# Plain float32 keys, values and scores, score tiles paired on 64-row halves of the array, and another order of the loads, in an attention and expert kernel on eight cores

## The chip, the cores and the metric

One Trainium2 chip, all eight of its cores. Each core computes 64 of the 512 tokens, and no core talks to another. The time is in device microseconds (us), of the slowest core. A core has TensorE (PE in the profile; PEld is its weight load), VectorE (DVE), ScalarE (ACT), GpSimd (POOL) and SyncE (SP), each with an instruction stream of its own that runs strictly in order. They meet only at semaphores. Transfers are issued from the streams of SP and ACT and carried by 16 DMA engines per core.

## What is computed

The reference, cut to what matters (the linear layers of q and of the output are quantised to 8 bits by row, keys and values are not):

```python
def attn(x, cond, mask, ...):                # C = 256, 16 heads of D = 16, 512 rows of cond
    q = w8a8_linear(x, wq, bq)               # dynamic 8-bit quantisation of x and wq
    k = cond @ wk.T + bk
    v = cond @ wv.T + bv
    scores = einsum('bhnd,bhld->bhnl', q, k) * inv_sqrt_d + mask[:, None]
    o = einsum('bhnl,bhld->bhnd', softmax(scores, -1), v)
    return w8a8_linear(o, wo, bo)
x = x + attn(layernorm(x), ctx, mask, ...)
x = x + ffn(layernorm(x), ...)   # router over 32 experts, top 8 cut at 0.8, silu(g) * u, down
```

## The kernel before

Everything is written by hand: the order of the instructions on each engine is the order of the code, each cross-engine dependence is a semaphore.

**Tiles.** The 64 tokens of a core are two groups (`GROUPS`) of T = 32. A score tile is 128 rows (4 heads of 32 tokens) by 512 keys, so there are 8 tiles, 4 per group. The PSUM is eight banks of 512 float32; score tile t goes to `SCORE_BANKS[t]`, tiles 4 to 7 reuse banks 0 and 1.

**Loads.** SP issues in this order: x, the two halves of ctx (by key position), wq, bqk, wv, wo, mask twice (one per group), bv, bo, x_dup twice, gate, then the expert weights: `gu_sb` in four transfers of 1.5 MB and `dn_sb` in two (L239 to L258). ACT issues only wk (L337). mask and x_dup are wanted four times over, on each quarter of the partitions: `to_broadcast([DUP, T, L])`, with DUP = 4 as the outermost size (L248, L252).

**Front.** PE runs ten filler products, then the key projection (`key_proj(c, m)`, L791, plain float32, 256 columns a time, c is the half of the channels and m that of the keys). DVE normalises x, quantises it and then wq (L463 to L469, both halves in place); PE transposes the quantised wq (`transposes`, L810), ACT copies it out as bfloat16 (L360), PE multiplies for q (L837). q is scaled and biased, then split into a float32r high and a low part (L499 to L508), as are the keys (`key_hi` on ACT L353, `key_lo` on DVE L494), ctx (`ctx_hi` on ACT L347, `ctx_lo` on POOL L303) and wv (`wv_hi` L349, `wv_lo` L489). POOL spreads each part of q over the heads with a mask, eight operations (L313).

**Scores and values.** `scores(t)` (L853) is three float32r products (high by high, high by low, low by high) of 512 columns. `value_proj(l)` (L803) is six products of 256 columns. Then per tile: `add_mask` on DVE (L517, sum and row extreme), `exponent` on ACT (L371), `transpose_probs` on PE (L862), a copy out on DVE or ACT (L527, L376), `values` on PE (L875). The quantised heads of group 0 are projected (L905), and `centre` (L582) gives `xc`, which PE transposes (L911).

**Experts.** `expand(g, j, u)` (L930) multiplies by the gate (u = 0) and up (u = 1) weights of step j, `contract(g, j)` (L946) by the down weights `dn_sb[:, j]`; these wait for the loads `ld_gu[j][u]` and `ld_dn[j]`. The quantising of wo (DVE L463, POOL L307, PE L810, ACT L411) is done ahead of the scores.

## Time and profile before

| | us |
| --- | --- |
| median of 3 runs | 66.98 |
| lowest and highest run | 66.89, 67.62 |
| profiled execution, span of its slowest core (core 1) | 66.5 |
| spans of the eight cores | 64.1 to 66.5 |
| PE busy on core 1 | 53.5 (80%) |
| DVE, ACT, POOL busy on core 1 | 40.6, 25.4, 14.1 |
| bytes loaded per core | 12.31 MB, mean 185 GB/s over the span |

The profiled execution has no time apart from its span; the median of the runs is 0.5 us over it. The span runs from the first to the last instruction of a core. A busy share is a mean over stages that have different limits: what bounds a stage is read from the wait that ends last in it. Since the metric is the slowest core, and the cores differ by 2.4 us, what bounds each of the cores is of interest.

### The profile page before, as it was taken

Reading aid. Unit: us, or ns where it says so; the run is one execution under the profiler, and the core shown is the slowest. Engines: PE = TensorE matmul, PEld = TensorE weight load, DVE = VectorE, ACT = ScalarE, POOL = GpSimd, SP = SyncE. Lnnn points to the kernel's source line nnn. Section 1 sums busy time; section 2 is a strip of 40 time slices with the busy share of each in tenths; the row PEclk is TensorE's granted clock in tenths of the full one; section 3 lists DMA queues with packets and bytes.
Section 4 is the critical chain, followed back from the end, with each engine's and each line's share of the span. In section 5 each row is a group of like instructions: output and inputs, shape, how many; then the busy total and the mean of one; then the engine's idle time right before and its main releaser. Section 6 shows DMA issues by size and latency. Waiting matters only on the chain.

```text
span 66.5 us, 1506 instructions; the slowest of 8 cores (64.1 to 66.5 us)
## 1 busy us (share of the span) xinstructions
PE 53.5 (80%) x555; PEld 32.6 (49%) x555; DVE 40.6 (61%) x150; ACT 25.4 (38%) x55; POOL 14.1 (21%) x38
## 2 busy tenths in 40 slices
PE   2997900079999999999939899489999999699930
PEld 0333600075889899786827555023443646243410
DVE  1027408991374799798915898961998469952030
ACT  2608534003442494655893505005213350322030
POOL 4500006905079997000001000000400000000000
PEclk9999999655579999999999999999999999999999
DMA  0577986378999999999999999962000000000000
GB/s 0 188 149 191 271 218 193 115 164 220 285 322 355 399 384 377 325 266 332 291 300 295 325 288 320 362 273 118 17 0 0 0 15 0 0 20 0 0 0 20
DMA packets 3270, 12.31 MB, mean 185 GB/s; under 512 B 576, under 2 KB 1728, under 8 KB 2496
## 3 DMA queue, kind: packets, MB, share of 16 engines
q1 hardware_dynamic: 3120, 11.96, 57.7%
q10 hardware_dynamic: 144, 0.26, 1.1%
q8 instruction: 4, 0.07, 0.4%
q14 instruction: 2, 0.02, 0.1%
HBM read 12.16 MB, written 0.07 MB: 184 GB/s over the span
## 4 chain that ended last, share of the span: by engine, by line
PE 64%; DMA 11%; DVE 11%; issue 6%; SPq 3%; ACT 1%; DVEq 0%; ACTq 0%
PE ps L930 14%; DMA wq_sb<-in_wq 11%; PE ps L946 9%; PE ps L853 8%; PE ps L791 5%; PE ps L862 5%; PE ps L803 4%; DVE wq_sb L469 3%; PE ps L938 3%; PE ps L875 2%; PE ps L810 2%; SPq L242 2%; PE ps L891 2%; PE ps L918 2%; PE ps L911 1%
## 5 line engine op out<-in xcount | busy, mean ns | idle before, releaser
L930 PE MATMUL ps<-gu_sb,xc_t 128*32 128x384 f32 x128 | 12.7, 490 | 1.2 <-issue 1.2
L930 PEld LDWEIGHTS ps<-gu_sb,xc_t 128*32 128x32 f32 x128 | 4.2, 109 | 5.9 <-issue 5.4
L946 PE MATMUL ps<-dn_sb,hid_t 128*32 128x256 f32 x96 | 6.6, 384 | 0.1
L371 ACT ACTIVATE prob<-neg_s,neg_max 128x512 f32<-128x512 f32 x8 | 5.8, 722 | 2.4 <-DVE neg_max L517 2.4
L517 DVE CUSTOM_DVE_ANT_0 neg_s<-ps,mask_sb 128x512 f32<-128x512 f32 x8 | 5.4, 690 | 1.8 <-PE ps L853 1.8
L791 PE MATMUL ps<-ctx_sb,wk_sb 128*128 128x256 f32 x16 | 5.9, 517 | 0.5 <-DMA ctx_sb<-in_ctx 0.5
L862 PE MATMUL ps<-ident,prob 128*128 128x128 f32 x32 | 5.0, 277 | 1.1 <-issue 1.1
L786 PE MATMUL ps<-fill 128*128 128x512 bf16 x11 | 4.8, 602 | 1.2 <-DVE fill L471 1.2
L810 PE MATMUL ps<-ident,wq_sb 128*128 128x128 f32 x4 | 1.1, 434 | 5.3 <-DVE wq_sb L469 5.3
L791 PEld LDWEIGHTS ps<-ctx_sb,wk_sb 128*128 128x128 f32 x16 | 3.9, 262 | 1.8 <-issue 1.3
L376 ACT COPY p_t<-ps 128x512 f32<-128x512 f32 x6 | 3.5, 583 | 3.1 <-PE ps L862 3.1
L862 PEld LDWEIGHTS ps<-ident,prob 128*128 128x128 f32 x32 | 3.7, 140 | 1.9 <-issue 1.5
L400 ACT COPY hid_t<-ps 128x384 f32<-128x384 f32 x4 | 1.9, 479 | 5.7 <-PE ps L938 5.7
L946 PEld LDWEIGHTS ps<-dn_sb,hid_t 128*32 128x32 f32 x96 | 2.7, 109 | 2.7 <-issue 2.0
L696 DVE TENSOR_TENSOR hid<-weighed,ps 128x384 f32<-128x384 f32 x4 | 2.2, 551 | 2.7 <-PE ps L930 2.6
L396 ACT ACTIVATE tanh<-ps,half_rstd 128x384 f32<-128x384 f32 x4 | 2.3, 580 | 3.6 <-PE ps L930 3.6
L853 PE MATMUL ps<-key_hi,q_head_hi 128*128 128x512 f32 x8 | 3.6, 446 | 0.0
L331 POOL TENSOR_TENSOR weighed<-gated,weight 128x384 f32<-128x384 f32 x1 | 0.8, 827 | 12.3 <-DVE gated L681 12.3
L810 PEld LDWEIGHTS ps<-ident,wq_sb 128*128 128x128 f32 x4 | 0.7, 216 | 5.5 <-DVE wq_sb L469 5.5
L702 DVE TENSOR_TENSOR y_sb<-ps,x 32x128 f32<-32x128 f32 x4 | 1.0, 274 | 3.8 <-PE ps L955 3.8
L853 PE MATMUL ps<-key_hi,q_head_lo 128*128 128x512 f32 x8 | 3.1, 393 | 0.0
L853 PE MATMUL ps<-key_lo,q_head_hi 128*128 128x512 f32 x8 | 3.1, 392 | 0.0
(151 smaller groups left out, 106.8 us busy)
## 6 DMA issues: line engine op xcount, KB each, us to landing
gu_sb<-in_gu SPq DMA_DIRECT2D x4, 1536.0 KB, 16.8
dn_sb<-in_down SPq DMA_DIRECT2D x2, 1536.0 KB, 29.4
ctx_sb<-in_ctx SPq DMA_DIRECT2D x2, 256.0 KB, 5.4
mask_sb<-in_mask SPq DMA_DIRECT2D x2, 256.0 KB
wk_sb<-in_wk ACTq DMA_DIRECT2D x1, 256.0 KB, 3.5
wq_sb<-in_wq SPq DMA_DIRECT2D x1, 256.0 KB, 7.5
wv_sb<-in_wv SPq DMA_DIRECT2D x1, 256.0 KB, 6.9
wo_sb<-in_wo SPq DMA_DIRECT2D x1, 256.0 KB, 7.7
```

What stands on the lines that cost most here:

```text
L371: a.activation(prob[:, t % RING, :], neg_s[:, t % RING, :], ACT.Exp, bias=neg_max[:, t:t + 1], scale=-1.0, accum_out=p_sum[:, t:t + 1]).th ...
L376: a.copy(p_t[:, t, :], bank(PT_BANKS[t % 2])).then_inc(s["pt_act"], 1)
L396: a.activation(tanh[:, j, :], bank(GATE_BANKS[j], W), ACT.Tanh, scale=half_rstd[:, g:g + 1]).then_inc(s["tanh"], 1)
L517: v.tensor_tensor_reduce(neg_s[:, t % RING, :], bank(SCORE_BANKS[t]), mask_sb[:, t // TILES, :], -1.0, BIG, ALU.add, ALU.min, neg_max[:, t ...
L786: mm(bank(i, FILL), fill[:, 0:P], fill[:], start=True, stop=True)
L791: ins = mm(ps[:, c, cut], wk_sb[:, k, c * P:(c + 1) * P], ctx_sb[:, k, cut], start=(k == 0), stop=(k == CK - 1))
L803: ins = mm(ps[:, 2 + l // 2, (l % 2) * C:(l % 2 + 1) * C], rows[:, k, l * P:(l + 1) * P], weights[:, k, :], start=(n == 0), stop=(n == len ...
L810: ins = nc.tensor.transpose(out[:, k, t * P:(t + 1) * P], src[:, t, k * P:(k + 1) * P], eye)
L853: ins = mm(bank(SCORE_BANKS[t]), q_head[:, g, heads, :].rearrange("p h t -> p (h t)"), keys[:, c, :], start=(n == 0), stop=(n == len(produ ...
L862: ins = nc.tensor.transpose(ps[:, PT_BANKS[t % 2], l * P:(l + 1) * P], prob[:, t % RING, l * P:(l + 1) * P], ident[:])
L930: ins = mm(ps[quarter(q), (UP_BANKS if u else GATE_BANKS)[j], 0:W], xc_t[:, g, k, quarter(q)], gu_sb[:, j, u, k, q, :], start=(k == 0), st ...
L946: ins = mm(ps[quarter(q), Y_BANKS[g], 0:C], hid_t[:, g * STEPS + j, t * P + q * T:t * P + (q + 1) * T], dn_sb[:, j, t, q, :], start=(j == ...
```

## The change

Keys, values, ctx, wv and q are kept as plain float32. A score tile becomes one product (its four heads of 16 channels take 64 rows, so the contraction is over those rows only), and two tiles of a pair stand on the upper and the lower 64 rows of the array, each with its own bank (`tile_position=(r * ROWS, 0)`). Channel c of the keys is projected over all 512 columns at once, and ctx is loaded by channel chunk k. The second half of wq is quantised on ACT, and its transpose is copied out half by ACT and half by DVE. Group 0 of the spread q is made on DVE, group 1 on POOL. The work on wo moves behind the first six score tiles. x, wq, bqk, wv, wo and gate are issued by ACT, wk and ctx by SP; mask and x_dup are four transfers each, one per quarter of the partitions. There are 8 fillers at the start, not 10.

```diff
         def _(sp):
-            sp.dma_start(x_sb[:], x).then_inc(ld["x"], 16)
-            for m in range(2):
-                cut = slice(m * L // 2, (m + 1) * L // 2)
-                sp.dma_start(ctx_sb[:, :, cut], ctx[:, :, cut]).then_inc(ld[f"ctx{m}"], 16)
-            sp.dma_start(wq_sb[:], wq).then_inc(ld["wq"], 16)
-            sp.dma_start(bqk_sb[:], bqk).then_inc(ld["bqk"], 16)
-            sp.dma_start(wv_sb[:], wv).then_inc(ld["wv"], 16)
-            sp.dma_start(wo_sb[:], wo).then_inc(ld["wo"], 16)
-            for g in range(GROUPS):
-                sp.dma_start(mask_sb[:, g, :], mask[g * T:(g + 1) * T, :].unsqueeze(0).to_broadcast([DUP, T, L])).then_inc(ld["mask"], 16)
+            by_token = lambda ap: ap.rearrange("(g t) n -> t g n", g=GROUPS)
+            sp.dma_start(wk_sb[:], wk).then_inc(ld["wk"], 16)
+            for k in range(CK):
+                sp.dma_start(ctx_sb[:, k, :], ctx[:, k, :]).then_inc(ld[f"ctx{k}"], 16)
+            for q in range(DUP):
+                sp.dma_start(mask_sb[quarter(q)], by_token(mask)).then_inc(ld["mask"], 16)
             sp.dma_start(bv_sb[:], bv.partition_broadcast(P)).then_inc(ld["bv"], 16)
+            for q in range(DUP):
+                sp.dma_start(x_dup[quarter(q)], by_token(x)).then_inc(ld["x_dup"], 16)
             sp.dma_start(bo_sb[:], bo.partition_broadcast(P)).then_inc(ld["bo"], 16)
-            for g in range(GROUPS):
-                sp.dma_start(x_dup[:, g, :], x[g * T:(g + 1) * T, :].unsqueeze(0).to_broadcast([DUP, T, C])).then_inc(ld["x_dup"], 16)
-            sp.dma_start(gate_sb[:], gate).then_inc(ld["gate"], 16)
...
         def _(pool):
-            for m in range(2):
-                cut = slice(m * L // 2, (m + 1) * L // 2)
-                pool.wait_ge(s["ctx_hi"], m + 1)
-                g.tensor_tensor(ctx_lo[:, :, cut], ctx_sb[:, :, cut], ctx_hi[:, :, cut], ALU.subtract).then_inc(s["ctx_lo"], 1)
+            for c in range(CK):
+                pool.wait_ge(s["q_mul"], c + 1)
+                g.tensor_scalar(q_f[:, c, :], q_mul[:, c, T:2 * T], bq_scaled[:, c:c + 1], None, ALU.add).then_inc(s["q_f"], 1)
+                pool.wait_ge(s["q_f"], c + 1)
+                g.tensor_tensor(q_head[:, 1, c], q_f[:, c, :].unsqueeze(1).to_broadcast([P, HT, T]),
+                                pair_mask[:].unsqueeze(2).to_broadcast([P, HT, T]), ALU.mult).then_inc(s["q_head_pool"], 1)
...
         def _(act):
-            act.dma_start(wk_sb[:], wk).then_inc(ld["wk"], 16)
+            act.dma_start(x_sb[:], x).then_inc(ld["x"], 16)
+            act.dma_start(wq_sb[:], wq).then_inc(ld["wq"], 16)
             act.wait_ge(s["c_small"], 1)
             a.activation(act_warm[:, 0:1], eps[:], ACT.Sqrt)
+            act.dma_start(bqk_sb[:], bqk).then_inc(ld["bqk"], 16)
+            act.dma_start(wv_sb[:], wv).then_inc(ld["wv"], 16)
+            act.dma_start(wo_sb[:], wo).then_inc(ld["wo"], 16)
...
+            act.dma_start(gate_sb[:], gate).then_inc(ld["gate"], 16)
...
+            act.wait_ge(s["wq_rs"], 1)
+            a.activation(wq_sb[:, 1, :], wq_sb[:, 1, :], ACT.Identity, bias=pos_round[:], scale=wq_rscale[:, 1:2]).then_inc(s["wqq_act"], 1)
...
-            keep_clock(3, 10)
+            keep_clock(3, 8)
...
-            def scores(t):
...
-                products = ((q_head_hi, key_hi), (q_head_hi, key_lo), (q_head_lo, key_hi))
-                for n, (q_head, keys) in enumerate(products):
-                    ins = mm(bank(SCORE_BANKS[t]), q_head[:, g, heads, :].rearrange("p h t -> p (h t)"), keys[:, c, :],
-                             start=(n == 0), stop=(n == len(products) - 1))
-                ins.then_inc(s["score"], 1)
+            def scores(g, c):
...
+                for r in range(PAIRS):
+                    t = g * TILES + c * PAIRS + r
+                    if SCORE_BANKS[t] in SCORE_BANKS[:t]:
+                        pe.wait_ge(s["sm"], max(b for b in range(t) if SCORE_BANKS[b] == SCORE_BANKS[t]) + 1)
+                    own = slice(r * ROWS, (r + 1) * ROWS)
+                    mm(bank(SCORE_BANKS[t]), q_head[own, g, c].rearrange("p h t -> p (h t)"), key[own, c, :],
+                       start=True, stop=True, tile_position=(r * ROWS, 0)).then_inc(s["score"], 1)
```

On PE, from the fillers to the first scores, the stream was (fill is the filler, xn the normalised x, x_diag the scales of x; 12 products of the split values follow, then the transposes of wo and the scores):

```order
L791 MATMUL ps<-ctx_sb,wk_sb 128x256 [waits ld_ctx0,ld_wk]
L791 MATMUL ps<-ctx_sb,wk_sb 128x256 x3
L823 MATMUL ps<-ident,xn 128x64 [waits s_xq,s_c_ident]
L823 MATMUL ps<-ident,xn 128x64
L810 MATMUL ps<-ident,wq_sb 128x128 [waits s_wqq]
L810 MATMUL ps<-ident,wq_sb 128x128 x3
L791 MATMUL ps<-ctx_sb,wk_sb 128x256 [waits ld_ctx1]
L791 MATMUL ps<-ctx_sb,wk_sb 128x256
L832 MATMUL ps<-x_diag,ones 128x64 [waits s_x_diag,s_c_ones]
L837 MATMUL ps<-xq_t,wqq_t 128x64 [waits s_xq_t,s_wqq_t]
L837 MATMUL ps<-xq_t,wqq_t 128x64 x3
L791 MATMUL ps<-ctx_sb,wk_sb 128x256 x2
```

and is now:

```order
L799 MATMUL ps<-x_diag,ones 128x64 [waits s_x_diag,s_c_ones]
L768 MATMUL ps<-ctx_sb,wk_sb 128x512 [waits ld_ctx1]
L768 MATMUL ps<-ctx_sb,wk_sb 128x512
L782 MATMUL ps<-ident,wq_sb 128x128 [waits s_wqq_act,s_wqq_dve]
L782 MATMUL ps<-ident,wq_sb 128x128 x3
L775 MATMUL ps<-wv_sb,ctx_sb 128x256 [waits ld_wv]
L775 MATMUL ps<-wv_sb,ctx_sb 128x256
L814 MATMUL ps<-xq_t,wqq_t 128x64 [waits s_xq_t,s_x_scale_all,s_wqq_t1,s_wqq_t0]
L814 MATMUL ps<-xq_t,wqq_t 128x64 x3
L775 MATMUL ps<-wv_sb,ctx_sb 128x256 x2
L831 MATMUL ps<-key,q_head 128x512 [waits s_key,s_q_head]
L831 MATMUL ps<-key,q_head 128x512
```

The transposes of wq moved behind the whole key projection, the values stand in between, and the first scores come after two of the four value projections; the transposes of wo are gone from here.

On DVE, from q to the first quantised heads, the stream was:

```order
L517 ISA neg_s,neg_max<-ps,mask_sb 128x512 [waits s_score]
L517 ISA neg_max 128x1
L522 TENSOR_TENSOR val<-ps,bv_sb 128x512 [waits s_v_mm]
L527 COPY p_t<-ps 128x512 [waits s_pt_mm] x2
L522 TENSOR_TENSOR val<-ps,bv_sb 128x512 [waits s_v_mm]
L517 ISA neg_s,neg_max<-ps,mask_sb 128x512 [waits s_expd,s_score]
L517 ISA neg_max 128x1
L715 TENSOR_REDUCE parity<-head_mask 128x2 [waits s_c_heads]
L717 COPY tok_eye<-ident 32x128 x4
L517 ISA neg_s,neg_max<-ps,mask_sb 128x512 [waits s_expd,s_score]
L517 ISA neg_max 128x1
L536 TENSOR_SCALAR o_odd<-ps,parity 128x64 [waits s_c_parity,s_pv]
```

and is now (the work on wo, three operations, now stands behind the sixth mask):

```order
L507 COPY p_t<-ps 128x512 [waits s_pt_mm]
L497 ISA neg_s,neg_max<-ps,mask_sb 128x512 [waits s_score]
L497 ISA neg_max 128x1
L507 COPY p_t<-ps 128x512 [waits s_pt_mm]
L502 TENSOR_TENSOR val<-ps,bv_sb 128x512 [waits s_v_mm,ld_bv]
L502 TENSOR_TENSOR val<-ps,bv_sb 128x512 [waits s_v_mm]
L497 ISA neg_s,neg_max<-ps,mask_sb 128x512 [waits s_expd,s_score]
L497 ISA neg_max 128x1
L497 ISA neg_s,neg_max<-ps,mask_sb 128x512 [waits s_expd,s_score]
L497 ISA neg_max 128x1
L449 TENSOR_REDUCE wo_amax<-wo_sb 128x2 [waits ld_wo]
L445 TENSOR_SCALAR wo_scale<-wo_amax 128x2 [waits s_dve_step]
```

The first copy of transposed probabilities (L507) now stands ahead of the fourth mask, so that mask waits for a transpose.

On SP, the issues were:

```order
L242 DMA ctx_sb<-in_ctx 128x2x256 x2
L243 DMA wq_sb<-in_wq 128x512
L244 DMA bqk_sb<-in_bqk 128x4
L245 DMA wv_sb<-in_wv 128x512
L246 DMA wo_sb<-in_wo 128x512
L248 DMA mask_sb<-in_mask 128x1x512 x2
L249 DMA bv_sb<-in_bv 128x256
L250 DMA bo_sb<-in_bo 128x256
L252 DMA x_dup<-in_x 128x1x256 x2
L253 DMA gate_sb<-in_gate 128x64
L256 DMA gu_sb<-in_gu 128x3072 x4
L258 DMA dn_sb<-in_down 128x3072 x2
```

and are now:

```order
L234 DMA wk_sb<-in_wk 128x512
L236 DMA ctx_sb<-in_ctx 128x512 x2
L238 DMA mask_sb<-in_mask 32x2x512 x4
L239 DMA bv_sb<-in_bv 128x256
L241 DMA x_dup<-in_x 32x2x256 x4
L242 DMA bo_sb<-in_bo 128x256
L245 DMA gu_sb<-in_gu 128x3072 x4
L247 DMA dn_sb<-in_down 128x3072 x2
```

gate has left SP, and each transfer of mask and x_dup now has 32 as its outermost size, where L248 and L252 have 4.

## Rows read from the trace of the kernel before

**Rows 1.** Page of core 1: head, and clock in 40 slices of 1.66 us.

```profile
span 66.5 us, 1506 instructions; the slowest of 8 cores (64.1 to 66.5 us)
...
PEclk9999999655579999999999999999999999999999
```

**Rows 2.** Core 6, chain that ended last: start us, us, what.

```profile
18.72 31.28 DMA dn_sb<-in_down
```

**Rows 3.** Core 1, chain that ended last: start us, us, what.

```profile
2.70 7.46 DMA wq_sb<-in_wq
...
21.12 2.76 PE ps L853 x12
...
37.09 0.44 PE ps L911 x2
...
42.28 1.24 issue
...
50.60 1.00 PE ps L946 x16
```

**Rows 4.** Core 6, windows: length, busy us by engine, clock, DMA share, GB/s.

```profile
13.00:17.00 4.00, 4.00 (x21) 3.00 (x21) 1.68 (x8) 1.92 (x4) 1.00 (x3) 0.74 0.26 99
```

**Rows 5.** Core 2, windows, columns as in rows 4.

```profile
2.00:10.00 8.00, 5.21 (x19) 2.58 (x17) 4.36 (x14) 4.58 (x9) 2.39 (x11) 1.00 0.83 230
...
18.00:40.00 22.00, 19.98 (x278) 14.67 (x280) 18.38 (x76) 11.69 (x28) 5.96 (x12) 1.00 1.00 331
```

**Rows 6.** Core 6, timeline of SP's issues: start us, us, what.

```profile
9.26 5.86 SPq L253 DMA_DIRECT2D gate_sb<-in_gate  x1
15.15 2.96 SPq L256 DMA_DIRECT2D gu_sb<-in_gu  x4
```

**Rows 7.** Core 1, timeline of PE: start us, us, what, idle before.

```profile
1.24 4.38 PE L786 MATMUL ps<-fill 128*128 128x512 bf16 x10 [1.24 <-DVE fill L471]
6.08 1.97 PE L791 MATMUL ps<-ctx_sb,wk_sb 128*128 128x256 f32 x8 [0.47 <-DMA ctx_sb<-in_ctx]
7.98 0.34 PE L823 MATMUL ps<-ident,xn 64*128 64x64 f32 x2
...
14.57 1.91 PE L791 MATMUL ps<-ctx_sb,wk_sb 128*128 128x256 f32 x4
```

**Rows 8.** Core 1, timeline of ACT, the second half of ctx.

```profile
8.42 0.62 ACT L347 CAST ctx_hi<-ctx_sb 128x512 fp32r<-128x512 f32 x1 [0.91 <-DMA ctx_sb<-in_ctx]
```

**Rows 9.** Core 4, windows, columns as in rows 4.

```profile
8.60:10.50 1.90, 1.90 (x6) 1.05 (x4) 1.47 (x4) 0.40 (x2) 1.19 (x5) 0.50 0.88 159
...
15.00:16.00 1.00, 1.00 (x8) 0.74 (x8) 0.00 (x0) 0.24 (x2) 0.01 (x1) 0.79 0.26 100
```

**Rows 10.** Core 4, timeline of PE, the first key projection.

```profile
7.67 2.85 PE L791 MATMUL ps<-ctx_sb,wk_sb 128*128 128x256 f32 x8 [2.17 <-DMA ctx_sb<-in_ctx]
```

**Rows 11.** Core 2, timeline of DVE, the first mask.

```profile
18.73 0.69 DVE L517 CUSTOM_DVE_ANT_0 neg_s<-ps,mask_sb 128x512 f32<-128x512 f32 x1 [0.93 <-PE ps L853]
```

**Rows 12.** Core 2, timeline of PE, the projection and the transposes of xc.

```profile
31.05 0.38 PE L905 MATMUL ps<-woq_t,oq_t 128*128 128x256 bf16 x2 [0.31 <-ACT oq_t L381]
...
33.00 0.44 PE L911 MATMUL ps<-ident,xc 128*128 128x128 f32 x2 [0.19 <-DVE xc L582]
```

**Rows 13.** Core 1, groups of instructions by form: busy us, mean ns, idle before.

```profile
L411 ACT ACTIVATE woq_t<-ps,neg_round 128x512 bf16<-128x512 f32 x1 | 0.7, 687 | 1.2 <-PE ps L810 1.2
...
L810 PE MATMUL ps<-ident,wo_sb 128*128 128x128 f32 x4 | 0.6, 272 | 0.0
```

**Rows 14.** Core 1, timeline of DVE.

```profile
14.14 0.67 DVE L463 TENSOR_REDUCE wo_amax<-wo_sb 128x2 f32<-128x512 f32 x1
...
22.00 0.69 DVE L517 CUSTOM_DVE_ANT_0 neg_s<-ps,mask_sb 128x512 f32<-128x512 f32 x1 [1.24 <-PE ps L853]
...
28.05 0.96 DVE L717 COPY tok_eye<-ident 32x128 f32<-32x128 f32 x4
```

**Rows 15.** Core 1, gu_sb, 38.5 to 38.7 us: ns min/median/max, starts.

```profile
L930 PE MATMUL ps<-gu_sb,xc_t x4: 510/510/510, 38.6 to 38.6; 128*32 128x384 f32 x4
```

193 lines of the change are left out of this document (85 added, 108 removed).

## The prediction

> **What bounds the kernel now.** I read the spans of the cores first, then on each core the chain that ended last, then windows of the DMA engines. The cores end between 64.1 and 66.5 us [rows 1], and for two different reasons. Everything after the product that first reads the second down weights is alike on all: on core 1 it starts at 50.60 and the span ends at 66.5 [rows 1, 3], so 15.9 us follow it. What lets it start differs. On core 6 the chain goes back from it through one transfer, `dn_sb`, that lands at 18.72 + 31.28 = 50.0 [rows 2]; with 15.9 that is the end of that core, near 66. On core 1 the chain is work: the load of wq, which lands at 2.70 + 7.46 = 10.16, then the front, scores from 21.12, xc at 37.09, down weights at 50.60 [rows 3]. So there are two limits about equally far out, the loads (50.0 + 15.9) and the compute of the slowest core (66.5), and a change that moves one alone gains next to nothing.
>
> Why the loads are late: from 13 to 17 us core 6 moves 99 GB/s with a DMA share of 0.26, about 4 of 16 engines, while core 2 moves 331 GB/s at a share of 1.00 from 18 to 40 [rows 4, 5]. The transfers then in turn are mask and x_dup, whose outermost size is 4. SP stands at the issue of gate behind them for 5.86 us and comes to the expert weights at 15.15 only [rows 6].
>
> **The loads after.** mask and x_dup have 32 as outermost size in the new code, so I expect all 16 engines to carry them. Estimate: by 10 us 8 us at 230 GB/s have moved 1.8 MB [rows 5]; the other 10.5 of the 12.3 MB take 31.7 us at 331 GB/s [rows 5]. The last load lands at about 42, with some tail 42 to 44, in place of 50. The Trainium skill (DMA: Bandwidth & Descriptors, section Queues, rings and completion order) says that a transfer uses the largest number of engines up to 16 that divides the slowest dimension of both sides; by that rule the old form gets 4 and the new one 16. The trace agrees for the old form, with the share of 0.26.
>
> **The compute after, term by term.**
>
> *Landing of the first ctx chunk.* wk and the first chunk now share the engines with x and wq, so 64 + 3 x 256 KB are asked for by then, as x, wk and both halves of ctx were before. The second half landed at 8.4 on core 1 [rows 8]; I take 7.8 for a usual core and 8.4 for the slowest. wq is quantised by 9.5 and is no longer waited for: its maximum can start at about 7.5, when x is done on DVE.
>
> *The clock.* PE stops at 1.24 + 0.8 x 4.38 = 4.7 after 8 fillers in place of 10 [rows 7], and stands for 3.1 us or more. Core 4 stood 2.17 us until 7.67, and had 0.50 of the clock (1.2 GHz) from 8.6 to 10.5 although PE was busy; it had the full 2.4 GHz again during 15 to 16, some 3 us after it had resumed for good [rows 9, 10]. On core 1 PE resumed at 13.67 (its idle ends there: 2.70 + 7.46, then 3.5 us of DVE) and the clock came back in the twelfth slice, near 19, 5 us later [rows 1, 3]. So a drop is likely right where the key projection starts, and comes back 3 to 5 us later. The drop that the old kernel has at 12 to 19 us goes away, since PE has no such gap any more.
>
> *PE from the ctx chunk to the first scores.* Four products of 256 columns take 1.97 at full clock, two take 1.91 at half [rows 7]. A projection over one chunk is two products of 512 columns: 1.97 full, 3.8 half. Starting at 7.8 at the half level until 10.7, 1.45 of the 1.97 is done; it ends at 11.2. Then transposes of x 0.34 and x_diag, alike, 0.34 [rows 7]; the second chunk 1.97; transposes of wq 0.6 (as those of wo [rows 13]); one value projection, two plain products of 256 columns, 0.98; products for q about 0.35; another value projection 0.98, which hides the scaling of q on DVE; the first pair of scores 0.98. Sum 6.5, so the first mask starts at A = 17.7. With the ctx chunk at 8.4 and the clock back near the later bound (half the extra 2 us lies on the first projection, the rest on what follows), A = 18.6 on the slowest core. Before, it was 22.0 on core 1 and 18.73 on core 2 [rows 11, 14].
>
> *The pair of scores.* Three products took 2.76 / 4 = 0.69 a tile [rows 3]. One plain float32 product of 512 columns takes 0.98. Two of a pair cost 0.98 if the halves of the array run together, 1.96 if not. No row has row halves; the nearest are products on 32-column quarters, of which four start at the same time, 38.6, each 0.51 long [rows 15]. I take them together, and keep 1.96 for the range. The Trainium skill (TensorEngine Tiling (Array Packing), section Key Properties) has a rule against it: a change of the tiling mode drains the array, and there are eight such changes now. By the row of the old kernel that has both kinds of product, a gap between them would show as idle time of PE, and the 1.24 us at 42.28 is the only such one and lies within one kind [rows 3]; by the rule the sum would be some tenths higher.
>
> *From the first mask to xc.* On core 2 it was 33.00 - 18.73 = 14.3 [rows 11, 12]. Changes: (1) after the second pair PE does two value projections, 1.97, before the first transpose of probabilities, so the copy that stands ahead of the fourth mask on DVE starts at A + 3.4 while three masks end at A + 1.9: 1.5 lost, of which 0.5 is got back where DVE idled later. (2) The scales of wo come into DVE, 0.67 and two small ones, 1.0; the head masks' copies, 0.96 [rows 14], left it: no change. (3) The seventh exponent stands on ACT behind the copy of wo, 0.69 [rows 13], which waits for its transposes on PE behind the heads: it starts at A + 11.4, 2.0 later than before, and all that ACT does until the projection (two copies, wo scales, quantised heads) moves with it, less 0.25 of idle time. So the projection, at 31.05 - 18.73 = 12.3 before [rows 11, 12], starts at 14.1, and xc at A + 16.0. This gives 1.7 back on each core.
>
> *The rest.* From xc to the down weights 50.60 - 37.09 = 13.5, with the 1.24 of unexplained wait in it [rows 3], and 15.9 after. Neither is touched. xc at 34.6 plus 13.5 is 48.1, and the loads land at 44 at the latest, so nothing is waited for there. Removed for free: the splits (ACT, DVE, POOL), which lay beside PE or only delayed wq.
>
> **Sum.** 18.6 + 16.0 + 13.5 + 15.9 = 64.0 as the span of the slowest core, against 66.5. The median of the runs stands 0.5 over the span (66.98), so 64.5.
>
> **The rivals.**
>
> *The clock does not drop, or only late.* For it: cores that stood under 2 us kept it. Against: 3.1 us of standing, and core 4. Then the first chunk takes 1.97 and A is 8.4 + 1.97 + 6.5 = 16.9: span 62.3, time 62.8.
>
> *The halves run one after the other.* For it: no row shows them together. Against: the quarters do. The first two pairs then take 3.9 in place of 1.96; DVE waits for tile after tile, and the first transpose comes 1.9 later, with up to 0.9 more in the second group: 66.4 to 67.3, about no change.
>
> *The loads don't come sooner.* The transfers of mask still run on few engines or the early phase is bound by something else: 50.0 + 15.9 + 0.5 = 66.4, no change. For it: also the windows before mask's turn are slow (230 GB/s). Against: the share of 0.26.
>
> *Slower: the half level lasts until the first scores.* All of PE's front is now plain float32, 1.97 + 6.5 = 8.5 us at full clock and 17 at half, so A would be 25 and the time 70.9. It decides once A passes 18.6 + 2.5 = 21.1, that is when the half level lasts some 5 us beyond what I take, until 17 or so. For it: the old kernel had it until 19 on core 1. Against: that began at 12, and PE now works without a gap.
>
> **How the numbers follow.** The forecast has 0.58 (its own range 63.2 to 65.8: A a us to either side, and the wait of 1.24), no drop 0.13, halves in turn 0.13, loads no sooner 0.07, slow clock or something as bad 0.09. The likeliest gives 64.5. The range is 62.6, which takes in most of no drop, to 66.9, which takes in the loads and most of the halves in turn. A measurement of this kernel tells about 1% from no change: 66.3 and 67.65 are the bounds. Faster: 0.58 + 0.13 + 0.05 of the edges of the middle cases = 0.76; within: 0.15; slower: 0.09.
>
> **What would show it.** In the changed kernel: SP's issue of the first gu weights ahead of 11 us, no stretch with a share near 0.26, the last down weights landed by 44; no PE wait for a DMA after the ctx chunks; the first mask at 17 to 19; the two scores of a pair starting within 0.3 us of each other; DVE idle after the third mask; the seventh exponent right after the copy of wo; xc 16 us after the first mask. It is wrong if down weights are still the last release of a core, or if scores of a pair stand a product apart.

## The result, and the profile after

The changed kernel takes 69.94 us (median of 4 runs, 69.42 to 70.22), the kernel before 67.30 on the same chip. The ratio is 1.039, with a 95% interval of 1.026 to 1.052: **slower**, by about 2.6 us, where 64.5 was forecast. (A ratio leaves out executions in which the cores of one die were disturbed, so it is not exactly the quotient of the medians; sums first, 16 fills and both, in the first call below, have no other executions, and their ratios rest on these.) The profiled execution took 69.42 with a slowest span of 67.7, 1.7 less.

The spans of the cores of the changed kernel run from 62.3 to 67.7, a wider spread than in [rows 1]:

```profile
core 0: 64.0 us, clock 0.973
core 1: 67.7 us, clock 0.949
core 2: 67.4 us, clock 0.949
...
core 4: 67.5 us, clock 0.975
...
core 6: 62.3 us, clock 0.971
core 7: 67.5 us, clock 0.949
```

The page of the changed kernel, on its slowest core, core 1: busy time, the granted clock by slices, and two groups (line, engine, operation, count, busy, mean ns, idle before and its releaser):

```profile
PE 56.3 (83%) x529; PEld 29.9 (44%) x529; DVE 37.0 (55%) x146; ACT 23.7 (35%) x53; POOL 8.8 (13%) x34
...
PEclk9999999999999999985556999999999999999999
...
L768 PE MATMUL ps<-ctx_sb,wk_sb 128*128 128x512 f32 x8 | 7.5, 1097 | 2.3 <-DMA ctx_sb<-in_ctx 2.3
...
L860 PE MATMUL ps<-p_sum_head,tok_eye 128*128 128x16 f32 x4 | 1.0, 322 | 3.3 <-POOL p_sum_head L312 3.3
```

DVE, ACT and POOL lost work, as meant (POOL 14.1 to 8.8). But PE is busy 56.3 in place of 53.5, with 529 records in place of 555, so its products are slower on average. The key projection is one of them: it takes 7.5 us where both of its parts at full speed take 3.9 (core 6). In the last row PE waits 3.3 us for `p_sum_head`, the operand of a product of 16 columns. The clock falls to 0.5 behind that wait (slices 19 to 22, from 30 us on), in place of at 12 to 19 us before [rows 1], and that again lengthens products.

The chain that ended last on core 1 of the changed kernel (start us, us, what), against [rows 3]:

```profile
1.24 5.80 DMA ctx_sb<-in_ctx
7.18 3.75 PE ps L768 x4
...
11.76 3.71 PE ps L768 x4
...
18.33 1.92 PE ps L831 x8
...
26.96 0.61 DVE wo_amax L449
28.06 0.93 POOL wo_sb L307 x2
28.99 1.16 POOL wo_diag L309 x2
30.48 0.58 PE ps L860 x2
31.06 2.01 PE ps L831 x4
33.07 1.01 PE ps L868 x16
34.08 1.06 PE ps L782 x4
...
39.78 0.44 DVE xc L562
40.26 0.44 PE ps L888 x2
...
51.72 1.00 PE ps L923 x16
```

xc comes to PE at 40.26; before it was 37.09 [rows 3]. Core 4 has nearly the same span, 67.5, for quite another reason; its chain is a load, of `dn_sb`:

```profile
19.29 32.19 DMA dn_sb<-in_down
```

It lands at 51.5; before, the latest of the eight cores had it at 50.0 [rows 2]. Windows of core 4 and of core 2 (busy time by engine, granted clock, DMA share, GB/s), against [rows 4]:

```profile
core 4: us, PE busy (x) PEld busy (x) DVE busy (x) ACT busy (x) POOL busy (x), PEclk, DMA share, GB/s
...
12.00:18.00 6.00, 6.00 (x30) 3.42 (x29) 2.82 (x8) 2.31 (x5) 1.69 (x4) 1.00 0.87 121
...
core 2: us, PE busy (x) PEld busy (x) DVE busy (x) ACT busy (x) POOL busy (x), PEclk, DMA share, GB/s
...
12.00:18.00 6.00, 6.00 (x22) 3.48 (x20) 1.20 (x4) 1.77 (x4) 0.33 (x1) 1.00 1.02 260
```

The share of 0.26 is gone, as forecast: the engines are busy at 0.87. Yet they move 121 GB/s on core 4, and 260 on core 2. SP comes to gu at 8.0 on core 4, in place of 15.15 [rows 6], but then stands at it, and is through with down only at 19.29.

`p_sum_head` holds the masked sums of the softmax. So there are three candidates. **Q**, the queue order: POOL works in order, and `p_sum_head` now stands behind the quantising of wo, which waits for DVE. **F**, the front at half the clock. **L**, the loads of unlucky cores. Under L, two guesses came up later: **H**, that bv and bo, each read by all 128 partitions from the same 1 KB of memory, make engines that read them at once slow; **P**, that small packets as such do.

### The profile page after: what moved, and what is told of

Its sections match the earlier page's. It is cut to its first block, busy times and chain, and to the rows that moved or that the text cites. A ratio compares the mean times of both kernels' runs of the same rounds, so it can differ in the third digit from the quotient of the medians.

```text
span 67.7 us, 1439 instructions; the slowest of 8 cores (62.3 to 67.7 us)
## 1 busy us (share of the span) xinstructions
PE 56.3 (83%) x529; PEld 29.9 (44%) x529; DVE 37.0 (55%) x146; ACT 23.7 (35%) x53; POOL 8.8 (13%) x34
## 4 chain that ended last, share of the span: by engine, by line
PE 61%; DVE 13%; DMA 9%; ACT 5%; issue 4%; POOL 3%; SPq 1%; DVEq 0%; ACTq 0%
PE ps L907 12%; PE ps L768 11%; PE ps L923 9%; DMA ctx_sb<-in_ctx 9%; PE ps L831 6%; PE ps L775 6%; DVE neg_s L497 3%; PE ps L782 3%; PE ps L915 3%; PE ps L868 2%; POOL wo_diag L309 2%; PE ps L895 2%; DVE p_t L507 2%; ACT p_t L362 1%; POOL wo_sb L307 1%
## 5 line engine op out<-in xcount | busy, mean ns | idle before, releaser
L907 PE MATMUL ps<-gu_sb,xc_t 128*32 128x384 f32 x128 | 11.9, 490 | 0.0
L768 PE MATMUL ps<-ctx_sb,wk_sb 128*128 128x512 f32 x8 | 7.5, 1097 | 2.3 <-DMA ctx_sb<-in_ctx 2.3
L907 PEld LDWEIGHTS ps<-gu_sb,xc_t 128*32 128x32 f32 x128 | 4.0, 109 | 4.0 <-issue 3.6
L831 PE MATMUL ps<-key,q_head 64*128 64x512 f32 x16 | 5.2, 752 | 0.0
L839 PEld LDWEIGHTS ps<-ident,prob 128*128 128x128 f32 x32 | 4.4, 163 | 1.6 <-ACT prob L357 0.8
L765 PE MATMUL ps<-fill 128*128 128x512 bf16 x9 | 4.0, 603 | 1.2 <-DVE fill L457 1.2
L768 PEld LDWEIGHTS ps<-ctx_sb,wk_sb 128*128 128x128 f32 x8 | 2.3, 323 | 5.4 <-issue 5.3
L775 PE MATMUL ps<-wv_sb,ctx_sb 128*128 128x256 f32 x16 | 4.2, 399 | 0.0
L860 PE MATMUL ps<-p_sum_head,tok_eye 128*128 128x16 f32 x4 | 1.0, 322 | 3.3 <-POOL p_sum_head L312 3.3
L775 PEld LDWEIGHTS ps<-wv_sb,ctx_sb 128*128 128x128 f32 x16 | 3.0, 207 | 1.0 <-issue 0.8
L852 PE MATMUL ps<-p_t,val 128*32 128x64 f32 x128 | 2.6, 222 | 0.1
```

The lines of the kernel that those rows point to most:

```text
L765: mm(bank(i, FILL), fill[:, 0:P], fill[:], start=True, stop=True)
L768: ins = mm(bank(c), wk_sb[:, k, c * P:(c + 1) * P], ctx_sb[:, k, :], start=(k == 0), stop=(k == CK - 1))
L775: ins = mm(ps[:, 2 + l // 2, (l % 2) * C:(l % 2 + 1) * C], ctx_sb[:, k, l * P:(l + 1) * P], wv_sb[:, k, :], start=(k == 0), stop=(k == CK ...
L831: mm(bank(SCORE_BANKS[t]), q_head[own, g, c].rearrange("p h t -> p (h t)"), key[own, c, :], start=True, stop=True, tile_position=(r * ROWS ...
L839: ins = nc.tensor.transpose(ps[:, PT_BANKS[t % 2], l * P:(l + 1) * P], prob[:, t % RING, l * P:(l + 1) * P], ident[:])
L852: ins = mm(ps[r * QUAD:(r + 1) * QUAD, PV_BANK + g, c * 2 * T:(c + 1) * 2 * T], val[:, l, ch:ch + QUAD], p_t[:, t, at:at + 2 * T], start=( ...
```

## The experiments

Five calls, each on one chip and beside the kernel before. Its median there was 68.38, 67.73, 69.40, 68.20 and 68.05, so kernels of different calls are compared by their ratio to it. Even that holds to about 2% only: the changed kernel itself had 1.039 on the first chip and 1.018 in the fourth call. In the diffs the semaphore increments at the ends of lines are left out.

**First call.** The sums first (`sums_of(i)` is the wait for the exponents of group i and its `p_sum_head`):

```diff
+            sums_of(0)
             pool.wait_ge(s["wo_rs"], 1)
...
             for k in range(CK):
                 g.tensor_scalar(wo_diag[:, k, :], ...)
-            for i in range(GROUPS):
...
+            sums_of(1)
```

> The changed kernel with one edit: on POOL the masked softmax sums of the first group (p_sum_head) are computed ahead of the quantising of wo and of its diagonals, in place of behind them. Theory Q (the queue order of POOL costs the time): TensorE's idle time of 3.3 us ahead of the product that reads p_sum_head goes to under 0.5 us on all cores, and the drop of the granted clock to 0.50 right behind it (30 to 35 us on core 1) goes with it; from the first mask to xc 20.7 us become 16 to 17.4, xc moves from 39.8 to about 35.5 to 36.5 on the slowest core, and the time falls by 3 to 4, from 69.9 to 66 to 67. Theory F (the front at the half clock level is the cost): the wait before that product is only exchanged for another one, and the time stays within 1 us of 69.9. Theory L (the loads bind): xc moves as Q says, but the expert products wait for dn_sb on several cores, spans stay above 67 and the time is 68.5 or more.

The fill products:

```diff
-            keep_clock(3, 8)
+            keep_clock(3, 16)
```

> The changed kernel with 16 products on the fill tile in front in place of 8. They took 0.45 us each (3.60 for 8, ending at 4.84); if the clock rises at about 4.8 as it did on the cores that had no gap, the further 8 take 0.21 each and end at 6.6, else 0.43 each and end at 8.3. Theory F: the first key projection then runs at the full level, both take 1.97 us in place of 3.75 and 3.78, the first mask starts at 16 to 17 in place of 19.5 on the slowest core, and the time falls by 2 to 3.5, to 66.5 to 68. Theory Q: the first mask may move, but the idle time of 3.3 us before the product that reads p_sum_head and the clock drop behind it stay, and from the first mask to xc 20 us or more remain; the gain is at most what the first mask gains. Theory L: the first mask moves by 2 to 3.5, the time by under 1.

Both edits:

> Both edits together: the sums of the first group ahead of wo's work on POOL, and 16 fill products. Theories Q and F together, with loads that are hidden: the gains add, 3 to 4 and 2 to 3.5, so the compute ends at 61 to 62.5 and the time is 62 to 64. Theory L: the last down weights land at 46 to 51.5, and 16 us follow their first product, so cores end at 62 to 67.5 whatever TensorE does; the slowest core of the eight ends near 67 with its chain going back through dn_sb, and the time is 67 to 69.

And in the kernel before, the form of two loads (the same four-fold lines as in the change):

```diff
-            for g in range(GROUPS):
-                sp.dma_start(mask_sb[:, g, :], mask[g * T:(g + 1) * T, :].unsqueeze(0).to_broadcast([DUP, T, L]))
+            for q in range(DUP):
+                sp.dma_start(mask_sb[quarter(q)], by_token(mask))
...
```

> The kernel before with only the form of two loads changed: the mask and the doubled x are loaded by four transfers each, one per quarter of the partitions, with 32 as the outermost size, in place of two each with 4 as the outermost size; order, splits and all products are those of before. Prediction's theory: the share of the DMA engines of 0.26 at 13 to 17 us goes, the last down weights land 4 to 8 us sooner than 50 on every core, and core 6, whose chain went through dn_sb, is released; the compute of the slowest core is unchanged, so the time is within 1 us of before (66 to 67.3). Theory L (packets of mask and x as such are slow, in whatever form): the last down weights land at 48 to 51 as before, since SP's issues only wait elsewhere.

| kernel | median us | ratio to before (95%) |
| --- | --- | --- |
| sums first | 69.87 | 1.025 (1.012 to 1.038) |
| 16 fills | 70.53 | 1.035 (1.025 to 1.044) |
| both | 69.49 | 1.018 (1.005 to 1.032) |
| before, new forms | 69.94 | 1.022 (1.009 to 1.035) |

No edit gained anything that can be told (theories Q and F had promised 66 to 68, and 62 to 64 for both edits), and yet each did to the work on the core what it was meant to. With the sums first, POOL of core 4:

```profile
24.71 0.22 POOL L307 TENSOR_TENSOR p_sum_head<-p_sum,tile_mask 128x16 f32<-128x16 f32 x1 [3.67 <-ACT prob L359]
27.90 0.94 POOL L313 TENSOR_SCALAR wo_sb<-wo_sb,wo_rscale 128x256 f32<-128x256 f32 x2 [2.97 <-DVE wo_rscale L448]
```

and its PE, which goes straight on from the values to the sums and the scores, at full speed (1.13 for four records, 2.08 in the changed kernel):

```profile
26.95 0.40 PE L862 MATMUL ps<-p_sum_head,tok_eye 128*128 128x16 f32 x2
27.27 1.13 PE L833 MATMUL ps<-key,q_head 64*128 64x512 f32 x4
```

From the first mask to xc all cores take 15.3 to 15.6 us, where the changed kernel takes 19.5 to 20.8. Q holds as a mechanism. With 16 fills, PE of core 1:

```profile
1.24 5.06 PE L765 MATMUL ps<-fill 128*128 128x512 bf16 x16 [1.24 <-DVE fill L457]
7.41 1.95 PE L768 MATMUL ps<-ctx_sb,wk_sb 128*128 128x512 f32 x4 [1.11 <-DMA ctx_sb<-in_ctx]
```

Both projections take 1.95 and 1.98 in place of 3.75 and 3.78, and first masks start at 14.6 to 16.1 on all cores, in place of 14.9 to 19.5. F holds as a mechanism too, and not on one core alone: over all profiled executions below, the first projection took more than 2.2 us on 38 of 48 cores with 8 fills and on none of 88 with 16. With both edits xc comes at 30.4 to 31.3 us, 9 us sooner than on core 1 of the changed kernel, and the time is 69.49, close to the 67 to 69 of theory L. What ends last then is a load on every core. With the sums first, on core 6:

```profile
20.23 31.97 DMA dn_sb<-in_down
```

The kernel before with the new forms has three cores with under 120 GB/s at 12 to 18 us. Of its cores 3 and 5:

```profile
core 3: us, PE busy (x) PEld busy (x) DVE busy (x) ACT busy (x) POOL busy (x), PEclk, DMA share, GB/s
...
12.00:18.00 6.00, 6.00 (x40) 5.09 (x40) 4.13 (x12) 2.88 (x5) 3.62 (x7) 1.00 0.82 97
...
core 5: us, PE busy (x) PEld busy (x) DVE busy (x) ACT busy (x) POOL busy (x), PEclk, DMA share, GB/s
...
12.00:18.00 6.00, 5.65 (x20) 4.34 (x21) 3.41 (x11) 1.49 (x3) 1.61 (x4) 0.50 1.09 310
```

Core 3, at 97 GB/s, gets its down weights at 19.97 + 31.54 = 51.5 and has the longest span. The other two, at 114 and 117 GB/s, had theirs by 47.6, and short spans (63.5 and 63.7): the slow stretch does not always end in late loads. So the form that was to bring the loads 4 to 8 us forward made this kernel about 2% slower (1.009 to 1.035): lucky cores were sooner (last big packets at 45.4), unlucky ones later (51.2; before all lay between 47.1 and 49.7; the last big packet is the end of the last 12 KB packet in the records of a core), and the time is that of the unluckiest of eight.

**Second call**, which looks for what makes cores unlucky. On top of the two edits, the rows of the biases apart, that is, each partition reads a row of its own (this kernel adds wrong biases, pieces of wo):

```diff
-            sp.dma_start(bv_sb[:], bv.partition_broadcast(P))
+            sp.dma_start(bv_sb[:], wo[:, 0, :])
...
-            sp.dma_start(bo_sb[:], bo.partition_broadcast(P))
+            sp.dma_start(bo_sb[:], wo[:, 1, :])
```

> The kernel with the sums first on POOL and 16 fill products, whose compute is done with xc by 31 us on every core and whose end is set by the loads (last big packet at 44.7 to 49.3 by core, small packets ended at 15.7 to 21.4). Edit: bv_sb and bo_sb are not the biases repeated from one row of 1 KB, but each of the 128 partitions reads its own 1 KB of wo (so the biases added are wrong; sizes and packets are the same). Theory H (many engines reading the same few addresses is what makes the unlucky cores late): no core has a stretch below 200 GB/s at 12 to 18 us, the last big packet ends within 45 to 47 on all cores, the time falls to 64.5 to 66. Theory P (the small packets as such, or traffic of the chip as a whole): some cores still have 100 to 140 GB/s in that stretch and end their loads at 48 to 52, and the time stays at 68 to 70.

The two edits with mask and x_dup in the old form (the diff above, the other way round):

> The kernel with the sums first and 16 fill products, but mask and x_dup loaded in the form of the kernel before: two transfers each with 4 as the outermost size. In the kernel before, the last big packets ended at 47.1 to 49.7, a narrow spread; with the new form they end at 44.6 to 52.6, depending on the core and the execution. Theory S (the new form makes the lucky cores sooner and the unlucky ones later, and the time is that of the unluckiest): the last big packets end within 46.5 to 50 on all cores, the slowest span is 66 or less and the time 67 to 68, 1 to 2.5 below the 69.5 of the same kernel with the new form. Rival (the prediction's: the new form is sooner or no worse): loads 1 to 3 us later on all cores, time 70 or more.

The two edits with small loads moved:

```diff
+            load_gu(0, 0)
             sp.dma_start(bv_sb[:], bv.partition_broadcast(P))
+            load_gu(0, 1)
             for q in range(DUP):
                 sp.dma_start(x_dup[quarter(q)], by_token(x))
             sp.dma_start(bo_sb[:], bo.partition_broadcast(P))
+            load_gu(1, 0)
+            load_gu(1, 1)
```

> The kernel with the sums first and 16 fill products, with the small transfers that are wanted late moved behind big ones on SP: bv behind the first 1.5 MB of gu, x_dup and bo behind the second; x_bo on POOL moves behind the work on wo. Theory H or P (small packets from 1 KB rows, all in one stretch at 10 to 18 us, cost 3 to 6 us on unlucky cores): between big packets they cost less, small packets lie beside transfers of 12 KB packets, no core is below 250 GB/s at 12 to 18 us, the last big packet ends at 44 to 47 on all cores and the time is 65 to 67. Rival (whatever is contended costs the same wherever it stands): last big packets still spread to 50 to 52 on some core, the time stays at 69 to 70.

And the changed kernel with the old forms alone:

> The changed kernel with one edit: mask and x_dup in the old form (outermost size 4). If the loads alone had cost the 2.6 us to the kernel before, the time falls to that of the kernel before, 67 to 68. If the compute of the slowest cores alone suffices for it (span 67.7 on cores 1, 2 and 7 with their chain in the key projection and the wait for p_sum_head), the time stays at 69 to 70 and the chain of the slowest core has no dn_sb in it. By the prediction (new form 4 to 8 us sooner) it would be slower than the changed kernel or the same.

Rows apart: 66.29 us (65.81 to 66.57), the first kernel below the one before (67.73), though 0.3 over the range that theory H gave. Its two slowest cores (64.0 and 63.7) had a clock of 0.85, the other six have spans of 59.9 to 62.0. All its cores move 301 to 357 GB/s at 12 to 18 us. Core 4 of it:

```profile
12.00:18.00 6.00, 6.00 (x33) 3.96 (x32) 3.43 (x11) 3.19 (x8) 3.07 (x6) 1.00 1.08 355
```

H holds, P falls: sizes and counts of the packets are the same as in the kernel with both edits, where two cores had 118 and 169. The old forms in the kernel with both edits gave 69.22 (67.79 to 69.40), with the spread of the last big packets narrower (46.0 to 49.1) but no time that can be told from the new forms: theory S missed its 67 to 68. The small loads moved gave 68.89 (68.59 to 71.65), no clear gain either; the slow stretch moved with them, to 225 to 269 GB/s at 24 to 30 us on four cores, and xc came at 31.2 to 34.7. The changed kernel with the old forms took 69.57, ratio 1.035 (1.028 to 1.042), and the chains of its slowest cores hold no load but that of ctx: within the 2% of above the compute alone suffices for the loss.

**Third call**, the same cure with right results: the host lays the biases out 128 times, as it lays out the weights.

```diff
-        "bv": a["L0_xattn_bv"],
+        "bv": np.broadcast_to(a["L0_xattn_bv"].reshape(1, C), (P, C)),
...
-            sp.dma_start(bv_sb[:], bv.partition_broadcast(P))
+            sp.dma_start(bv_sb[:], bv)
```

(and bo alike). All three edits; this one alone in the changed kernel; alone in the kernel before; all three with the old forms:

> The changed kernel with three edits: the sums of the first group first on POOL, 16 fill products, and bv and bo laid out 128 times in memory, so that each partition loads its own 1 KB in place of all 128 reading the same 1 KB. Theory H: as with 1 KB pieces of wo in their place (66.3 us, spans of undisturbed cores 59.9 to 62.0), no core falls below 200 GB/s at 12 to 18 us, the last big packet ends at 43.5 to 46, and the time is 65 to 66.5, faster than the kernel before by 1 to 2.5. Rival (those low times came from where wo lies, not from the 128 different rows): last big packets spread to 48 to 52 again and the time is 68 to 70.

> The changed kernel with bv and bo laid out 128 times alone. The loads of every core end by 46, but the compute of the slowest cores is what it was: span 67.5 to 68.3 on cores whose first mask starts at 19 to 20, with the wait of 3.3 us for p_sum_head. Theory Q+F (the compute alone suffices for the whole loss): time 69 to 70, chain of the slowest core without dn_sb. Rival (the loads alone are the loss, and the compute of the slow cores is slow through them, ctx landing late by the same contention): ctx lands sooner, the first masks of all cores stand at 15 to 17, and the time is 66 to 67.5.

> The kernel before with bv and bo laid out 128 times alone. In it mask and x_dup go over few engines (share 0.26 on core 6), with the rows of bv and bo read between them. Theory H, with the compute of core 1 unchanged (span 65 to 66.5): the last big packets end 0.5 to 2 us sooner than 47.1 to 49.7, and the time falls by at most 1, since its slowest cores are bound by compute nearly as late. Rival (the row read 128 times costs nothing where few engines are at work): big packets end at 47 to 50 as before, the time within 0.3 of it.

> The kernel with all three edits, but mask and x_dup in the form of the kernel before (outermost size 4). This tests the prediction's term for the loads (new form: all 16 engines, loads end at 42 to 44 in place of 50) where nothing else is in the way: with the form of before the share falls to 0.6 to 0.8 for some 6 us, the last big packets end 1.5 to 3 us later than with the new form, at 46 to 48, and since dn_sb binds, the time is 1.5 to 2.5 above the kernel with all three. Rival (the form does nothing): the same time within 0.5.

| kernel | median us | ratio to before (95%) |
| --- | --- | --- |
| all three | 66.08 | 0.954 (0.948 to 0.960) |
| changed, rows apart | 69.74 | 1.008 (1.003 to 1.013) |
| before, rows apart | 68.95 | 0.996 (0.992 to 1.001) |
| all three, old forms | 68.61 | 0.979 (0.970 to 0.988) |

With rows apart alone, all loads end by 47.4, and the slowest cores are those with first masks at 19.4 to 19.9 and spans of 67.6 to 68.0: theory Q+F for the time of 69.74. The ratio of 1.008 lies 1 to 3% below those of the changed kernel, which is as much as the chips differ. In the kernel before the rows cost nothing that can be told. And the form is worth a part of what the prediction gave it, once nothing else is in the way: 68.61 against 66.08 is 2.5 us, and 1.8 between the lowest executions (67.39 and 65.63). Core 1 with the old forms, where the share is low for 12 us:

```profile
6.00:12.00 6.00, 5.02 (x19) 2.36 (x16) 3.13 (x11) 3.69 (x8) 0.42 (x4) 1.00 0.62 177
12.00:18.00 6.00, 5.92 (x28) 3.67 (x28) 2.50 (x9) 0.70 (x2) 1.69 (x4) 1.00 0.62 191
```

**Fourth and fifth call**, for the shares: the changed kernel again, two kernels that lack one edit, and all three; then the kernel that lacks the third edit beside one whose biases stand 8 times in memory, each row read by 16 partitions:

```diff
-            sp.dma_start(bv_sb[:], bv.partition_broadcast(P))
+            sp.dma_start(bv_sb[:], bv.unsqueeze(0).to_broadcast([16, 8, C]))
```

> The changed kernel with two of the three edits: the sums of the first group first on POOL, and bv and bo laid out 128 times. 8 fill products as in the changed kernel, so the first masks of unlucky cores still start at 19 to 20. From the first mask to xc 15.5 us, so xc at 35 there, plus 11.5 and 16 to the end: 62.5 on these, while cores whose loads end at 47 to 48 end at 63 to 64. Theory Q+H (the two edits carry the gain): time 65.5 to 67, within 1 us of the kernel with all three. Theory F (the half level on the front is the greater part): time 68 or more.

> The changed kernel with the other two of three: 16 fill products and bv and bo laid out 128 times, the sums of the first group still behind wo on POOL. First mask at 15 to 16 on all cores, from there to xc still 20 to 21 us with the wait of 3.3 us, xc at 35 to 36.9 on all, span 63 to 65. Theory F+H: time 65 to 66.7. Theory Q (the wait is the greater part): xc stays 4 to 6 us later than with all three, but since the loads end at 44 to 48 only the part of it beyond the loads shows, and the time is 66 to 67.5, 0.5 to 1.5 above the kernel with all three.

> The changed kernel itself, once more, beside the two kernels with two edits each and the one with all three on one chip. The kernel before took 67.3, 68.4, 67.7 and 69.4 on four chips, so only times of one chip are told apart to 1 us. If all of the earlier comparisons hold: 69.5 to 70.5, that is 3 to 4.5 above the kernel with all three. If the chip matters more than the kernel: less than 1.5 above it.

> The kernel with all three edits, once more on the chip of the others. All theories that hold so far: 65.5 to 67, the lowest of the four; loads end at 44 to 48.5, xc by 31.7 on every core, and the slowest core's chain goes through dn_sb. If the sums edit or the fill edit adds nothing once the bias rows are apart, it lies within 0.5 of the kernel that lacks it.

> The changed kernel with the sums first on POOL and 16 fill products, bv and bo read by all 128 partitions from the same 1 KB, once more, beside the one below. Theory H: one to three cores have 97 to 170 GB/s at 12 to 18 us, loads on them end 3 to 6 us later than on the others, and against the kernel before the ratio is 1.00 to 1.03 (it was 1.02), where it was 0.947 and 0.954 with each row read once. If the earlier gap came from the chips: a ratio of 0.96 or lower.

> The same kernel, but each bias stands 8 times in memory, so that a row of 1 KB is read by 16 partitions in place of 128 (or of one). It is a change of size for theory H. If the cost grows with how many reads meet at one row: at most a small part of the loss is left, no core below 250 GB/s at 12 to 18 us, ratio to the kernel before 0.95 to 0.97. If any reading of the same rows by several engines at a time costs as much: ratio 1.00 to 1.03, cores at 97 to 170 GB/s as with one row.

| kernel | median us (lowest to highest) | ratio to before (95%) |
| --- | --- | --- |
| changed, again | 69.49 (68.82 to 69.81) | 1.018 (1.008 to 1.027) |
| sums and rows | 66.16 (64.28 to 68.04) | |
| fills and rows | 66.62 (66.50 to 68.75) | 0.977 (0.968 to 0.986) |
| all three | 64.67 (64.35 to 68.09) | 0.947 (0.940 to 0.955) |
| sums and fills | 67.85 (66.18 to 69.41) | |
| three, 8 rows | 64.40 (64.23 to 66.97) | 0.949 (0.942 to 0.957) |

Taken from the kernel with all three (or with 8 rows), the rows cost 67.85 - 64.40 = 3.4 us, and 1.9 between the lowest executions; the quotient of medians of sums and fills is 67.85 / 68.05 = 0.997, just under the 1.00 to 1.03 of theory H. The sums cost 66.62 - 64.67 = 1.9, and 2.1 between the lowest. The fills cost 66.16 - 64.67 = 1.5, but nothing between the lowest (64.28 and 64.35), so what they are worth in time stays open: the profiled execution of sums and rows, its fastest, has first masks at 14.1 to 17.0 and no core with both projections at half the speed, against the 19 to 20 that was expected. Alone on the changed kernel, none of the three gave a gain that can be told from the 2% between chips. Sixteen readers to a row do no harm that shows. In the seven profiled executions with the new forms and the shared row (without the one that moved the small loads), 14 of 56 cores moved under 200 GB/s at 12 to 18 us; in the seven with the new forms and rows apart or 8 rows, none of 56, the lowest 277. The last big packet of the 14 ended at 46.1 to 52.6, median 48.2; of the other 42, at 44.1 to 49.5, median 46.2; with rows apart or 8 rows, at 42.5 to 48.4, median 45.0. So the shared row goes with later loads on the other cores too. Core 1 of sums and fills, and core 1 of the same with 8 rows:

```profile
12.00:18.00 6.00, 6.00 (x33) 3.93 (x32) 3.53 (x11) 2.91 (x7) 1.69 (x4) 1.00 0.96 155
```

```profile
12.00:18.00 6.00, 5.36 (x26) 3.42 (x27) 3.50 (x11) 2.25 (x5) 2.85 (x6) 1.00 1.09 309
```

The kernel with all three edits beats both, the one before by 5%, in each of two calls. It is bound by loads: the chain of its slowest core, core 2 of the fourth call (span 62.6):

```profile
11.00 35.56 DMA dn_sb<-in_down
```

## Why the prediction was wrong

Two of its steps failed, and each of them alone puts a core at 67.5 or more: the stretch from the first mask to xc on core 1, and the landing of the loads on core 4. On core 1 the sum was 18.6 + 16.0 + 13.5 + 15.9 = 64.0. The trace has 19.5 + 20.7 + 11.5 + 16.0 = 67.7. The steps in turn:

- **From the first mask to xc, 16.0: the first step that failed.** It found 20.7. Its part (2), "the scales of wo come into DVE, 0.67 and two small ones", followed the moved work on DVE, PE and ACT, and left out POOL, where wo_sb (0.93) and wo_diag (1.19) wait for those scales and `p_sum_head` stands behind them. Before, it stood behind `wo_diag` too, but the scales did not come late (`wo_amax` at 14.14 [rows 14]), and on core 1 `wo_diag` began at 23.50 and `p_sum_head` at 26.04. The prediction named what queues behind the wo transposes, not what queues behind the wo scales. 3.3 us are wait, and most of the rest is the half clock that follows it (scores 2.08 in place of 1.13). With the sums ahead of wo the same stretch is 15.3 to 15.6: the other parts of the term were right to half a microsecond.
- **First mask at 18.6, slowest core.** It came at 19.5 (19.2 and 19.4 on two more cores, 14.9 to 18.0 on the rest), so the term was nearly right, by luck, as two errors nearly cancelled: ctx landed at 7.0, not 8.4, and the half level lasted through both key projections (3.75 and 3.78), not through one and a little. Nor was it a drop, as the prediction had it: the eight fills of core 1 already ran at half the speed (the last section), and nothing between them and the end of the second projection is at full speed. The rival of the half level until the first scores put its point of decision at A > 21.1; A didn't get there, but on four cores (1, 2, 5 and 7) the second projection still took 3.78, and the case was given 0.09. The loss that was measured is not that rival's.
- **xc to the down weights, 13.5** was 11.5: both the unexplained wait of 1.24 and 0.8 more went. All of it lies in 32 products with the gate and up weights, 1.92 + 1.24 + 1.49 = 4.65 on the chain before (from 40.36, L930) and 2.58 now (from 43.53, L907); the cause stays open. 15.9 behind it was right.
- **Loads by 42 to 44: the second step that failed.** They landed at 51.5 on core 4, and last big packets ended at 44.6 to 51.1 over the cores. The sign that the prediction itself gave for being wrong, down weights as the last release of a core, stands on cores 3 and 4. The share of 0.26 did go, so a part of the mechanism was right (all 16 engines at work), and 1.8 to 2.5 us of its gain show in the third call. Missed was that the early stretch has a second limit, the biases' rows: the estimate took the rate of the old kernel, 230 GB/s up to 10 us and 331 from there on, and core 4 moved 121 from 12 to 18 us. With these rows apart the last big packets ended at 42.5 to 48.4, so 42 to 44 was a little early even then. The rival "loads no sooner" names something else that binds the early phase, but not what, and had 0.07. The rule on the number of engines, which the prediction takes from the Trainium skill (DMA: Bandwidth & Descriptors), stands in the section Why a DMA increments its semaphore by 16 and not by 1; the trace agrees for the new form as well, with a share of 0.87 to 1.02.
- **Halves of the array.** Right: four tiles of scores take 1.92 (L831, eight records), 0.48 each, where one product of 512 columns by itself takes 0.98 (L768), so the two of a pair run together. The Trainium skill (TensorEngine Tiling (Array Packing), section Key Properties) says that a change of the tiling mode drains TensorE. In this trace no idle time shows at the changes into L831 and out of it on core 1, so the some tenths that the prediction allowed for by that rule don't show either.
- **0.5 from span to median.** In the profiled executions here the time stands 1.7 to 1.8 over the slowest span (69.42 - 67.7, 65.81 - 64.0, 64.35 - 62.6), and about 1.95 in the two kernels made from the one before (69.55 - 67.6, 68.27 - 66.3). By these the span of 66.5 before belongs to an execution of about 68.3, not to the median of 66.98. With 1.75 in place of 0.5 the same sum gives 65.8, still inside the range. 3.7 us of spans and 1.2 of this make up the 4.9 between 64.5 and 69.42.

That single repairs gained nothing that can be told fits the shape that the prediction itself began with, two limits about equally far out. It then treated loads and compute as settled, one number each; both had become a spread over the cores, and eight cores draw from it in each execution.

## What to carry to other kernels

When work is moved on one engine, list what stands behind its dependents on every other in-order queue, helpers of 0.2 us included; a small operation behind a late wait cost 3.3 us and, right behind it, some 7 us at half the clock. Where several limits are level, judge an edit in a kernel in which the others are lifted, since alone it may show nothing. And with eight cores, read the spread of a stage over all of them, not its value on one: an edit that makes most cores sooner and a few later can make the kernel slower.

## What the runs showed of the hardware

**One row of 1 KB read by 128 partitions slowed the stretch in which it was read**, where mask and x_dup went over all engines, on one to three cores of eight in each execution, to 97 to 169 GB/s at 12 to 18 us with a share of 0.62 to 0.96: the engines count as busy and move little. Read by 16 partitions, or by one, it didn't (277 GB/s and more). Which part of the memory is at fault, and which cores are hit, was not tried. The Trainium skill (DMA: Bandwidth & Descriptors, section Rules for kernel authors) says that an outermost size below 16, such as a leading broadcast of c copies, confines a transfer to at most c engines. The trace agrees for mask and x_dup (rows apart and all else alike, a share of 0.62 on core 1 with size 4, 1.02 to 1.11 on all cores with 32), and the cure with 8 rows, whose outermost size is 16, has 1.04 to 1.10.

**A granted clock of 1.00 at the start of a trace can be a gap in the record.** On core 1 of the changed kernel it reads 1.00 from 7 to 11 us (the number ahead of the last two of the window),

```profile
7.00:11.00 4.00, 3.82 (x5) 1.32 (x6) 1.67 (x6) 0.00 (x0) 0.42 (x4) 1.00 1.07 276
```

where the first projection takes 3.75, against 1.96 for the same on core 6: 1.2 in place of 2.4 GHz. The trace of core 1 has no record of the clock ahead of 16.4 us (core 6: ahead of 4.1), and where there is none the window reads 1.00. So the lengths of equal products are the better witness, and by them the clock had not fallen on core 1: it had not yet risen. Of its nine fills eight stand at the start and one at 39.7 us; the median is 634 ns, and the last one, at full speed, takes 379 (ns min/median/max, starts):

```profile
L765 PE MATMUL ps<-fill x9: 379/634/634, 1.2 to 39.7; 128*128 128x512 bf16 x9
```

PE of the changed kernel on core 1 (two rows), core 6 and core 0:

```profile
1.24 3.60 PE L765 MATMUL ps<-fill 128*128 128x512 bf16 x8 [1.24 <-DVE fill L457]
7.18 3.75 PE L768 MATMUL ps<-ctx_sb,wk_sb 128*128 128x512 f32 x4 [2.34 <-DMA ctx_sb<-in_ctx]
...
6.01 1.96 PE L768 MATMUL ps<-ctx_sb,wk_sb 128*128 128x512 f32 x4 [1.50 <-DMA ctx_sb<-in_ctx]
...
6.55 3.75 PE L768 MATMUL ps<-ctx_sb,wk_sb 128*128 128x512 f32 x4 [1.72 <-DMA ctx_sb<-in_ctx]
```

and core 2 of the kernel with all three edits:

```profile
1.24 5.52 PE L767 MATMUL ps<-fill 128*128 128x512 bf16 x16 [1.24 <-DVE fill L459]
8.73 1.95 PE L770 MATMUL ps<-ctx_sb,wk_sb 128*128 128x512 f32 x4 [1.97 <-DMA ctx_sb<-in_ctx]
```

After 3.60 us of fills a stand of 1.72 us went with the half level; after 5.52 us of them a stand of 1.97 did not. The stand doesn't settle it: in the kernel with sums and rows, core 4 had 3.59 us of fills and a stand of 2.31, and its first projection took 1.95. With 8 fills it differed from core to core; with 16 the first projection was at full speed on all 88 cores.
